# Causal mask of an attention layer: between strips of 64 tokens in spare rows of q and k, within strips by 64-row matmuls

## The chip, the cores and the metric

The kernel runs on one core of a Trainium2 chip. The metric is the time of one execution on the device, in microseconds (us): the median of three runs is 266.3 us, and the three lie between 266.22 and 266.32 us.

## The reference, cut to what matters

Eight sequences of 256 tokens and 256 features go through an attention layer with 16 heads of 16 features, and then through a linear layer with ternary weights, each behind a layer norm and with a residual.

```python
qkv = layernorm(x) @ w_qkv + b_qkv          # split into q, k, v, 16 heads of 16
q = q * cos + rotate_half(q) * sin           # the same for k
logits = q @ k.T / sqrt(16)
logits = where(causal, logits, -9e15)        # causal: lower triangle, 256 x 256
attn = softmax(logits) @ v
x = x + attn @ w_o + b_o
x = x + layernorm(x) @ ternary(weight).T + bias
```

## The kernel before

**Stages.** The program is written out by hand for five engines that wait for each other by semaphores. Each sequence goes through four turns, in which it is called z, a, b and c. In a turn TensorE (PE) works on up to four sequences at once, in the order that the last `turn` function lists: z gets its q and k projections (`qk_project`, L807 and L828), a its v projection, the transposes of q and k to head-major form (`qk_transpose`, L858) and its scores with fills 0 to 3, b the rest of its scores (fills 4 and 5), its transposed scores and the first half of the products with v (`scores_t`, L904, and `values`, L927), and c the rest of these, its output projection and the ternary layer (L946). Three turns fill the pipeline, six run in full (a loop of three rounds with two turns each), two empty it. Each of the other engines has its own `turn` with its own order.

**The scores, and why there are two sets.** Softmax needs each row's maximum. `scores` computes the logits with the query tokens on partitions, only so that VectorE (DVE) can take maxima along the keys (`maxima`, L671). `scores_t` computes them again transposed, already less the maximum, and ScalarE (ACT) takes the exponential (L494). GpSimd (POOL) then zeroes the part above the diagonal (`causal`, L395).

**Operands.** q and k are split into a high and a low part so that three 16-row products in the fast fp32r format give the precision of fp32. A head so takes 48 rows of the contraction (`PROD` = 48), padded to 64 (`ROWS`). Two heads share the 128 partitions of `q_t` and `k_t`: one in rows 0 to 63, one in 64 to 127. Rows 48 and 49 of a head hold ones in k, and in q zeros until the split maximum is written there by a DMA; `scores_t` contracts all 64 rows, `scores` only the first 48. Rows 50 to 63 hold zeros in both. `fill_constants` on POOL sets them once, in `q_parts` and `k_parts`, from which the transposes are made.

**A score fill.** `scores(a, m)` fills both banks of `score_ps`, bank r with the heads of half r. Fills 0 and 1 take the first 128 query tokens against 128 keys, four heads in a bank; fills 2 to 5 take the last 128 query tokens against 256 keys, two heads in a bank. A fill first waits until DVE has read the maxima of the fill before. Then two full-array matmuls (L871), one for each bank, add the mask to the diagonal blocks of 128 x 128: the stationary operand is an identity of 128 rows in bf16, the moving one the triangle of -9e15, once for each head, 512 columns in fills 0 and 1 and 256 in the others. Then come the products of q and k (L877), for each pair of heads one matmul in the upper half of the array's rows and one in the lower:

```python
for dst in score_ps:                                   # L869
    diagonal = dst[:].rearrange("p (h k) -> p h k", k=keys)[:, :, keys - P:keys]
    mm(diagonal, ident_bf[:], mask_bf[:, 0:len(pairs), :], start=True, stop=False, ...)
for i, u in enumerate(pairs):                          # L874
    for r, dst in enumerate(score_ps):
        rows = slice(ROWS * r, ROWS * r + PROD)
```

**Other places that the change touches.** `masks` on DVE makes the bf16 identity and the mask from a constant table (L597 to L599), once, in the first turn, between the two halves of `low_weights`. `qk_project` of the first sequence waits for all of POOL's memsets, `qk_transpose` of the first for the masks. `busy_start` and `busy_end` (L784, L790) are matmuls of zeros that PE does in the first and last turns; nothing reads what they make.

Of the kernel before, what the change touches and what calls it, by code (L numbers as in the profile page):

```python
# [34 lines left out]
F32 = mybir.dt.float32  # L35
F32R = mybir.dt.float32r
BF16 = mybir.dt.bfloat16
# [4 lines left out]
P = 128  # L42
B, S, D = 8, 256, 256
# [5 lines left out]
ROWS = 64  # L49
PROD = 3 * HD  # L50
# [5 lines left out]
EPS = 1e-5  # L56
TERNARY_EPS = 1e-10
MASKED = -9e15

TAB_COS, TAB_SIN = 0, HD  # L60
TAB = HD + 2 * HD
# [67 lines left out]
def layer_kernel(nc, x, w_qkv, b_qkv, w_o, b_o, w_f, b_f, consts, out):  # L129
    ctx = ExitStack()  # L130
    with ctx:
        def sb(name, shape, dt=F32):
            return ctx.enter_context(nc.sbuf_tensor(name, shape, dt))
# [7 lines left out]
        ident = const[:, C_ID:C_MASK]  # L141
        ident_bf = sb("ident_bf", [P, P], BF16)
        ident_r = sb("ident_r", [P, P], F32R)
        mask_bf = sb("mask_bf", [P, 4, P], BF16)
        wqkv = sb("wqkv", [P, C, 3 * D])
        wqk_h = sb("wqk_h", [P, C, QK], F32R)
        wqk_l = sb("wqk_l", [P, C, QK], F32R)
# [219 lines left out]
        def _(pool):  # L367
# [4 lines left out]
            def fill_constants(_):  # L372
# [6 lines left out]
                nc.gpsimd.memset(k_parts[:, :, :, PROD:PROD + 2].bitcast(F32), 1.0).then_inc(memsets, 1)  # L379
                nc.gpsimd.memset(k_parts[:, :, :, PROD + 2:ROWS].bitcast(F32), 0.0).then_inc(memsets, 1)  # L380

            def inverse_deviation(dst, mv, var_sem, step_sem, made_sem, s):

                wait_apart(pool, var_sem, s.count(1, 1), pool_passed)
                nc.gpsimd.tensor_scalar(dst[:, 0], mv[:, :, 1], 1.0, EPS, ALU.mult, ALU.add).then_inc(step_sem, 1)  # L385
                wait(pool, step_sem, s.count(1, 1))
                nc.gpsimd.tensor_tensor(dst[:, 1], dst[:, 0], minus_half[:], ALU.pow).then_inc(made_sem, 1)  # L387
# [156 lines left out]
        def _(dve):  # L544
# [48 lines left out]
            def masks(_):  # L593


                dve.wait_ge(consts_in, 16)
                nc.vector.tensor_copy(ident_bf[:], ident).then_inc(masks_made, 1)  # L597
                nc.vector.tensor_copy(ident_r[:], ident).then_inc(masks_made, 1)
                nc.vector.tensor_copy(mask_bf[:], spread(const[:, C_MASK:C_END], 1, 4)).then_inc(masks_made, 1)  # L599

            def ternary_sum(_):

# [163 lines left out]
        def _(pe):  # L766
# [51 lines left out]
            def qk_project(a, t):  # L818
                if t == 0:
                    if first(a):  # L820
                        pe.wait_ge(bias_made, 2)
                        pe.wait_ge(wl_made, 4)
                        pe.wait_ge(memsets, 10)
                    wait(pe, xnh_made, a.count(1, 1))
                    wait(pe, xnl_made, a.count(1, 1))
                    wait_qkt_of_last(pe, a, 5)
                dst = (a1_ps if t == 0 else a0_ps)[:]
                mm(dst, ones_r[:], bias_rows[:], start=True, stop=False)  # L828
                project(dst, wqk_h, wqk_l, t, start=False).then_inc(qk_ps, 1)
# [9 lines left out]
            def qk_transpose(a, n):  # L839
                if n == 0:  # L840
                    wait(pe, low_made[0], a.count(1, 1))
                    wait(pe, low_made[1], a.count(1, 1))
                    if first(a):
                        pe.wait_ge(masks_made, 3)
                    wait(pe, rope_mul, a.count(2, 2))
                if n == 1:
                    wait(pe, v_made, a.count(1, 1))
                if n == 2 and a.c > 0:
                    wait(pe, max_done, a.count(FILLS, 0))
                if n >= 4:  # L850
                    wait_qkt_evacuated(pe, a, n - 4)
                for i in range(2):
                    u = 2 * (n % 4) + i
                    for t in range(T):
                        parts = (q_parts if n < 4 else k_parts)[:, t, 2 * u:2 * u + 2, :]

                        dst = qkt_banks[n % 4][:, i * S + t * P:i * S + (t + 1) * P]
                        last = nc.tensor.transpose(dst.bitcast(F32R), parts.rearrange("p h n -> p (h n)"), ident_r[:])  # L858
                last.then_inc(qkt_ps, 1)

            def scores(a, m):

                if m == 0:
                    wait_qkt_evacuated(pe, a, 7)
                    wait_qkt_evacuated(pe, a, 5)
                n = 2 * m
                _, t, pairs, keys = score_fill(n)
                wait(pe, max_done, a.count(FILLS, n))
                for dst in score_ps:  # L869
                    diagonal = dst[:].rearrange("p (h k) -> p h k", k=keys)[:, :, keys - P:keys]  # L870
                    mm(diagonal, ident_bf[:], mask_bf[:, 0:len(pairs), :], start=True, stop=False,  # L871
                       skip_group_check=True)

                for i, u in enumerate(pairs):  # L874
                    for r, dst in enumerate(score_ps):
                        rows = slice(ROWS * r, ROWS * r + PROD)
                        last = mm(dst[:, i * keys:(i + 1) * keys], q_t[a.slot][rows, u, t * P:(t + 1) * P],  # L877
                                  k_t[a.slot][rows, u, 0:keys], start=False, stop=u == pairs[-1],
                                  skip_group_check=True)
                        if u == pairs[-1]:  # L880
                            last.then_inc(score_done, 1)
# [179 lines left out]
```

## Time and profile before

| | |
|---|---|
| median of three runs | 266.3 us (266.22 to 266.32) |
| profiled execution, first to last instruction (span) | 263.1 us |
| profiled execution, its own time in full | not listed; the median less the span is 3.2 us |
| PE busy | 227.1 us, 86% of the span |
| PE loading weights (beside the matmuls) | 161.1 us, 61% |
| DVE busy | 181.3 us, 69% |
| ACT busy | 125.6 us, 48% |
| POOL busy | 109.7 us, 42% |
| mean granted TensorE clock | 0.966 of full speed |

The profile is one execution of the program, taken by the hardware. PE stands for matmuls and PEld for loads of the stationary operand, which run beside matmuls. A group of instructions is named by its line of the program, its engine and its operation. The chain is found from the last instruction backwards: each step is followed to what released it, or to the instruction before it on its engine. A matmul's recorded length includes its way through the array, so that neighbours overlap in the record: what one costs is the distance from its start to the next one's.

### The profile page before, as it was taken

The numbers are of one execution on the slowest core, as the hardware profiler recorded it, in microseconds if no ns is written. First come the engines' busy times: TensorE is split into PE (matmuls) and PEld (weight loads), VectorE is DVE, ScalarE is ACT, GpSimd is POOL, SyncE is SP. The second block draws the span as 40 slices with busy tenths as digits, with TensorE's granted clock in tenths as the row PEclk, the third lists the DMA queues.
The fourth block names the chain that finished last, engine by engine and source line by source line (L and its number), as shares of the span: only waits on it lengthen the run. The fifth ranks groups of instructions, "written<-read, shape, count | busy, mean of one in ns | idle before, by whom it ended". The sixth has DMA issues, their size and how long they took to land.

```text
span 263.1 us, 5737 instructions
## 1 busy us (share of the span) xinstructions
PE 227.1 (86%) x1957; PEld 161.1 (61%) x1968; DVE 181.3 (69%) x396; ACT 125.6 (48%) x244; POOL 109.7 (42%) x195
## 2 busy tenths in 40 slices
PE   0486977997999999999999999999999999879874
PEld 0146536754876687668756876687668666545533
DVE  1957776699868786888678777977797778430251
ACT  3515230847363846374637463756475544146100
POOL 2424130268038803870387138613861483076030
PEclk9999985899999999999999999999999999988997
DMA  6950000000000010001000100000000001000101
GB/s 209 280 172 0 2 1 0 5 2 2 2 5 2 1 43 5 2 0 41 4 0 0 42 2 0 10 33 2 0 22 23 0 0 39 10 0 0 42 0 40
DMA packets 6105, 6.88 MB, mean 26 GB/s; under 512 B 427, under 2 KB 5675, under 8 KB 6092
## 3 DMA queue, kind: packets, MB, share of 16 engines
q1 hardware_dynamic: 5804, 5.92, 6.9%
q10 hardware_dynamic: 288, 0.79, 0.8%
q8 instruction: 8, 0.13, 0.2%
q14 instruction: 5, 0.04, 0.1%
HBM read 4.34 MB, written 2.10 MB: 24 GB/s over the span
## 4 chain that ended last, share of the span: by engine, by line
PE 55%; DVE 27%; issue 9%; ACT 3%; POOL 2%; DMA 2%; DVEq 0%; POOLq 0%; ACTq 0%
PE c_ps L946 12%; DVE neg_max L671 9%; PE a_ps L807 8%; PE score_ps L877 7%; PE pv_ps L927 7%; PE score_ps L871 6%; PE scoret_ps L904 4%; PE a_ps L858 3%; DVE xn L547 3%; PE c_ps L773 3%; PE score_ps L858 2%; POOL rstd L387 2%; DVE x L716 2%; DVE stats L553 2%; ACT probs L494 2%
## 5 line engine op out<-in xcount | busy, mean ns | idle before, releaser
L494 ACT ACTIVATE probs<-scoret_ps 128x512 f32<-128x512 f32 x96 | 52.5, 603 | 44.6 <-PE scoret_ps L904 44.5
L671 DVE TENSOR_REDUCE neg_max<-score_ps 128x2 f32<-128x512 f32 (+1 forms) x96 | 61.6, 682 | 12.2 <-PE score_ps L877 12.0
L395 POOL TENSOR_SCALAR_AFFINE_SELECT probs<-probs 128x256 f32<-128x256 f32 (+1 forms) x96 | 46.8, 506 | 18.8 <-ACT probs L494 18.1
L385 POOL TENSOR_SCALAR rstd<-mean_var 128x2 f32<-128x2 f32 x17 | 3.3, 192 | 107.0 <-DVE mean_var L556 107.0
L871 PE MATMUL score_ps<-mask_bf,ident_bf 128*128 128x256 bf16 (+1 forms) x88 | 20.8, 312 | 9.5 <-DVE neg_max L671 7.9
L904 PE MATMUL scoret_ps<-q_t,k_t 64*128 64x256 f32 (+1 forms) x256 | 25.2, 296 | 3.7 <-ACT probs L494 3.6
L877 PE MATMUL score_ps<-k_t,q_t 48*128 48x128 f32 (+1 forms) x256 | 27.3, 312 | 0.0
L877 PEld LDWEIGHTS score_ps<-k_t,q_t 48*128 48x128 f32 x256 | 18.3, 189 | 13.9 <-issue 13.9
L927 PE MATMUL pv_ps<-probs,v 128*32 128x128 f32 (+1 forms) x512 | 26.4, 336 | 0.0
L904 PEld LDWEIGHTS scoret_ps<-q_t,k_t 64*128 64x128 f32 x256 | 18.3, 188 | 9.3 <-ACT probs L494 6.2
L485 ACT CAST q_t<-a_ps 128x512 fp32r<-128x512 f32 x16 | 9.4, 589 | 28.4 <-PE a_ps L858 28.4
L927 PEld LDWEIGHTS pv_ps<-probs,v 128*32 128x32 f32 x512 | 14.0, 111 | 8.8 <-POOL probs L395 0.6
L315 POOL TENSOR_TENSOR roped<-rope_c,rope_s 128x256 f32<-128x256 f32 x18 | 12.8, 733 | 14.1 <-DVE rope_s L642 14.1
L637 DVE TENSOR_TENSOR rope_c<-a_ps,const 128x512 f32<-128x512 f32 x18 | 12.3, 685 | 9.1 <-PE a_ps L807 9.1
L871 PEld LDWEIGHTS score_ps<-mask_bf,ident_bf 128*128 128x128 bf16 x96 | 6.0, 98 | 20.5 <-DVE neg_max L671 17.1
L729 DVE TENSOR_TENSOR xs<-c_ps,x_bias 128x512 f32 (+1 forms) x8 | 5.5, 692 | 16.6 <-PE c_ps L946 16.6
L946 PE MATMUL c_ps<-wf_t,xn_t 128*128 128x256 f32 x64 | 16.9, 411 | 0.0
L476 ACT CAST q_parts<-roped 128x512 fp32r<-128x512 f32 x16 | 10.1, 631 | 14.3 <-POOL roped L315 12.0
L547 DVE TENSOR_SCALAR xn<-xs,mean_var,rstd 128x256 f32 (+1 forms) x18 | 9.0, 541 | 10.6 <-POOL rstd L387 10.6
L512 ACT COPY o_t<-pv_ps 128x512 f32<-128x512 f32 x16 | 9.5, 592 | 14.1 <-PE pv_ps L927 14.1
L807 PE MATMUL a_ps<-wqk_h,xn_h 128*128 128x512 f32 x36 | 16.1, 448 | 0.0
L946 PE MATMUL c_ps<-wo,attn_t 128*128 128x256 f32 x64 | 15.7, 388 | 0.0
(109 smaller groups left out, 471.0 us busy)
## 6 DMA issues: line engine op xcount, KB each, us to landing
xs<-in_L_attn_x SPq DMA_DIRECT2D x8, 256.0 KB, 7.3
out_y<-xs SPq DMA_DIRECT2D x8, 256.0 KB, 2.2
wqkv<-in_L_attn_w_qkv ACTq DMA_DIRECT2D x2, 384.0 KB, 4.7
qkv_bias<-in_L_attn_b_qkv SPq DMA_DIRECT2D x1, 384.0 KB, 7.3
wo<-in_L_attn_w_o SPq DMA_DIRECT2D x1, 256.0 KB, 7.5
wf<-in_L_ffn_weight SPq DMA_DIRECT2D x1, 256.0 KB, 9.0
q_t<-max_t SPq DMA_DIRECT2D x16, 16.0 KB
const<-in_consts SPq DMA_DIRECT2D x1, 176.0 KB, 4.7
```

What stands on the lines that cost most here:

```text
L315: last = eng.tensor_tensor(dst, cos, sin, ALU.add)
L395: nc.gpsimd.affine_select(out=blk, in_=blk, compare_op=ALU.is_ge, fill=0.0, base=0, pattern=[[0, blk.shape[1]], [1, P]], channel_multiplie ...
L494: nc.scalar.activation(probs[n // 6][:, n % 6, :], scoret_ps[n % 2][:], ACT.Exp).then_inc(exp_done, 1)
L547: last = nc.vector.tensor_scalar(dst[:, t], src[t], mv[:, t, 0:1], rs[:, 1, t:t + 1], ALU.subtract, ALU.mult)
L671: nc.vector.tensor_reduce(neg_max[:, t, r, pairs.start:pairs.stop], score_ps[r][:].rearrange("p (h k) -> p h k", k=keys), AX.X, ALU.max, n ...
L807: last = mm(dst, xpart[:, c, toks], wpart[:, c, :], start=start, stop=c == C - 1 and xpart is xn_l)
L858: last = nc.tensor.transpose(dst.bitcast(F32R), parts.rearrange("p h n -> p (h n)"), ident_r[:])
L871: mm(diagonal, ident_bf[:], mask_bf[:, 0:len(pairs), :], start=True, stop=False, skip_group_check=True)
L877: last = mm(dst[:, i * keys:(i + 1) * keys], q_t[a.slot][rows, u, t * P:(t + 1) * P], k_t[a.slot][rows, u, 0:keys], start=False, stop=u == ...
L904: last = mm(dst[:, i * width:(i + 1) * width], k_t[b.slot][rows, u, t * P:(t + 1) * P], q_t[b.slot][rows, u, t * P:S], start=True, stop=True)
L927: last = mm(pv_ps[VW * i:VW * (i + 1), base + t * P:base + S], v[b.slot][:, t, 4 * g + i, :], src, start=t == 0, stop=t == 1)
L946: last = mm(c_ps[:, cols], src_t[:, c, t * P:(t + 1) * P], w[:, c, :], start=c == 0, stop=c == C - 1)
```

## The change

The mask is taken apart by strips of 64 tokens. Between strips, a whole strip of keys is masked for a whole strip of queries. That now comes out of the contraction: rows 50, 51 and 52 of a head (`BELOW` = 50, three rows for four strips) hold ones in q and -2^53 in k such that the product is -2^53 where the key's strip lies behind the query's, and zero elsewhere. POOL writes these rows with six more memsets, behind a wait for its own earlier ones, and the products of q and k contract all 64 rows of a head in place of 48. Within a strip, the triangle is still added by matmuls, now of 64 rows: two for each bank, one for each strip of the diagonal block, with half of the identity, or of an identity with its halves swapped, as the stationary operand. A fill has four such matmuls, of 256 columns in fills 0 and 1 and of 128 in the others, in an order in which the two halves of the array's rows take turns. `masks` on DVE makes the swapped identity and the triangle in four copies in place of one. The last fills' waits, the order of the steps on each engine and the loads from memory stay as they are.

```diff
--- before.py
+++ after.py
@@ -56,6 +56,10 @@
 EPS = 1e-5
 TERNARY_EPS = 1e-10
 MASKED = -9e15
+STRIP = 64
+BELOW = PROD + 2
+STRIP_MASK = -2.0 ** 53
+MEMSETS = 16
 
 TAB_COS, TAB_SIN = 0, HD
 TAB = HD + 2 * HD
@@ -141,7 +145,8 @@
         ident = const[:, C_ID:C_MASK]
         ident_bf = sb("ident_bf", [P, P], BF16)
         ident_r = sb("ident_r", [P, P], F32R)
-        mask_bf = sb("mask_bf", [P, 4, P], BF16)
+        swap_bf = sb("swap_bf", [P, P], BF16)
+        tri_bf = sb("tri_bf", [P, 4, STRIP], BF16)
         wqkv = sb("wqkv", [P, C, 3 * D])
         wqk_h = sb("wqk_h", [P, C, QK], F32R)
         wqk_l = sb("wqk_l", [P, C, QK], F32R)
@@ -379,6 +384,15 @@
                 nc.gpsimd.memset(k_parts[:, :, :, PROD:PROD + 2].bitcast(F32), 1.0).then_inc(memsets, 1)
                 nc.gpsimd.memset(k_parts[:, :, :, PROD + 2:ROWS].bitcast(F32), 0.0).then_inc(memsets, 1)
 
+                pool.wait_ge(memsets, 10)
+                for s in range(S // STRIP - 1):
+                    t, at = divmod(s * STRIP, P)
+                    nc.gpsimd.memset(q_parts[at:at + STRIP, t, :, BELOW + s:BELOW + 3].bitcast(F32),
+                                     1.0).then_inc(memsets, 1)
+                    t, at = divmod((s + 1) * STRIP, P)
+                    nc.gpsimd.memset(k_parts[at:at + STRIP, t, :, BELOW + s:BELOW + s + 1].bitcast(F32),
+                                     STRIP_MASK).then_inc(memsets, 1)
+
             def inverse_deviation(dst, mv, var_sem, step_sem, made_sem, s):
 
                 wait_apart(pool, var_sem, s.count(1, 1), pool_passed)
@@ -596,7 +610,11 @@
                 dve.wait_ge(consts_in, 16)
                 nc.vector.tensor_copy(ident_bf[:], ident).then_inc(masks_made, 1)
                 nc.vector.tensor_copy(ident_r[:], ident).then_inc(masks_made, 1)
-                nc.vector.tensor_copy(mask_bf[:], spread(const[:, C_MASK:C_END], 1, 4)).then_inc(masks_made, 1)
+                for r in range(2):
+                    rows, cols = (slice(STRIP * i, STRIP * (i + 1)) for i in (r, 1 - r))
+                    nc.vector.tensor_copy(swap_bf[:, rows], ident[:, cols]).then_inc(masks_made, 1)
+                    nc.vector.tensor_copy(tri_bf[rows], spread(const[rows, C_MASK + STRIP * r:C_MASK + STRIP * (r + 1)], 1, 4)
+                                          ).then_inc(masks_made, 1)
 
             def ternary_sum(_):
 
@@ -820,7 +838,7 @@
                     if first(a):
                         pe.wait_ge(bias_made, 2)
                         pe.wait_ge(wl_made, 4)
-                        pe.wait_ge(memsets, 10)
+                        pe.wait_ge(memsets, MEMSETS)
                     wait(pe, xnh_made, a.count(1, 1))
                     wait(pe, xnl_made, a.count(1, 1))
                     wait_qkt_of_last(pe, a, 5)
@@ -841,7 +859,7 @@
                     wait(pe, low_made[0], a.count(1, 1))
                     wait(pe, low_made[1], a.count(1, 1))
                     if first(a):
-                        pe.wait_ge(masks_made, 3)
+                        pe.wait_ge(masks_made, 6)
                     wait(pe, rope_mul, a.count(2, 2))
                 if n == 1:
                     wait(pe, v_made, a.count(1, 1))
@@ -866,14 +884,17 @@
                 n = 2 * m
                 _, t, pairs, keys = score_fill(n)
                 wait(pe, max_done, a.count(FILLS, n))
-                for dst in score_ps:
-                    diagonal = dst[:].rearrange("p (h k) -> p h k", k=keys)[:, :, keys - P:keys]
-                    mm(diagonal, ident_bf[:], mask_bf[:, 0:len(pairs), :], start=True, stop=False,
-                       skip_group_check=True)
+                for i in range(2):
+                    for r, dst in enumerate(score_ps):
+                        rows = slice(ROWS * r, ROWS * (r + 1))
+                        at = keys - P + i * STRIP
+                        diagonal = dst[:].rearrange("p (h k) -> p h k", k=keys)[:, :, at:at + STRIP]
+                        mm(diagonal, (ident_bf if i == r else swap_bf)[rows, :], tri_bf[rows, 0:len(pairs), :],
+                           start=i == 0, stop=False, skip_group_check=True)
 
                 for i, u in enumerate(pairs):
                     for r, dst in enumerate(score_ps):
-                        rows = slice(ROWS * r, ROWS * r + PROD)
+                        rows = slice(ROWS * r, ROWS * (r + 1))
                         last = mm(dst[:, i * keys:(i + 1) * keys], q_t[a.slot][rows, u, t * P:(t + 1) * P],
                                   k_t[a.slot][rows, u, 0:keys], start=False, stop=u == pairs[-1],
                                   skip_group_check=True)
```

## Rows read from the trace of the kernel before

**Rows 1.** Windows view, one full turn: length, busy time (and instructions) by engine, clock, DMA.

```profile
131.04:157.03 25.99, 24.81 (x236) 18.39 (x237) 20.51 (x46) 14.82 (x30) 12.82 (x23) 1.00 0.03 11
```

**Rows 2.** Chain of waits, in one full turn: start us, length us, what.

```profile
131.04 0.49 DVE xn L547
131.53 1.21 DVE neg_max L671 x2
...
132.78 0.60 PE score_ps L871 x2
...
144.96 0.39 PE score_ps L871 x2
```

**Rows 3.** Chain of waits, mask steps before the full turns.

```profile
27.65 0.38 PE score_ps L871
...
41.40 0.61 PE score_ps L871 x2
...
66.86 0.34 PE score_ps L871 x2
```

**Rows 4.** Timeline, weight loads: start, length, out<-in, rows*columns, count [idle before <-releaser].

```profile
132.77 0.11 PEld L871 LDWEIGHTS score_ps<-mask_bf,ident_bf 128*128 128x128 bf16 x2 [0.77 <-DVE neg_max L671]
133.31 0.52 PEld L877 LDWEIGHTS score_ps<-k_t,q_t 48*128 48x128 f32 x8 [0.42 <-issue]
133.75 0.30 PEld L904 LDWEIGHTS scoret_ps<-q_t,k_t 64*128 64x128 f32 x4
...
137.68 0.11 PEld L871 LDWEIGHTS score_ps<-mask_bf,ident_bf 128*128 128x128 bf16 x2 [0.20 <-issue]
138.00 0.30 PEld L877 LDWEIGHTS score_ps<-k_t,q_t 48*128 48x128 f32 x4 [0.21 <-issue]
...
142.63 0.18 PEld L871 LDWEIGHTS score_ps<-mask_bf,ident_bf 128*128 128x128 bf16 x2 [0.16 <-DVE neg_max L671]
...
144.96 0.11 PEld L871 LDWEIGHTS score_ps<-mask_bf,ident_bf 128*128 128x128 bf16 x2 [0.27 <-DVE neg_max L671]
```

**Rows 5.** Groups by shape, weight loads: last before the bar busy us, mean ns.

```profile
L877 PEld LDWEIGHTS score_ps<-k_t,q_t 48*128 48x128 f32 x256 | 18.3, 189 | 13.9 <-issue 13.9
...
L807 PEld LDWEIGHTS a_ps<-wqk_h,xn_h 128*128 128x128 f32 x36 | 6.7, 187 | 5.3 <-issue 4.5
...
L871 PEld LDWEIGHTS score_ps<-mask_bf,ident_bf 128*128 128x128 bf16 x96 | 6.0, 98 | 20.5 <-DVE neg_max L671 17.1 <-issue 1.7 <-ACT k_t L485 0.5
```

**Rows 6.** Timeline, DVE, fills 4 and 5 of a full turn.

```profile
143.02 0.69 DVE L729 TENSOR_TENSOR xs<-c_ps,x_bias 128x512 f32 x1 [0.44 <-PE c_ps L946]
143.63 1.28 DVE L671 TENSOR_REDUCE neg_max<-score_ps 128x2 f32<-128x512 f32 x2
...
145.82 1.29 DVE L671 TENSOR_REDUCE neg_max<-score_ps 128x2 f32<-128x512 f32 x2 [0.24 <-PE score_ps L877]
```

**Rows 7.** Timeline, DVE, first turn.

```profile
7.03 3.08 DVE L547 TENSOR_SCALAR xn<-xs,mean_var,rstd 128x256 f32<-128x256 f32 x2 [1.10 <-POOL rstd L387]
...
10.85 0.21 DVE L598 CAST ident_r<-const 128x128 fp32r<-128x128 f32 x1
10.98 0.41 DVE L599 CAST mask_bf<-const 128x512 bf16<-128x512 f32 x1
11.32 0.74 DVE L568 TENSOR_TENSOR wqk_l<-wqkv,wqk_h 128x256 fp32r<-128x256 f32 x2
```

**Rows 8.** Timeline, POOL, the last memsets of the first turn.

```profile
9.10 0.14 POOL L379 MEMSET k_parts<- 128x64 f32 x1
9.19 0.47 POOL L380 MEMSET k_parts<- 128x448 f32 x1
```

**Rows 9.** Windows view, three stretches: columns as in rows 1.

```profile
37.10:47.40 10.30, 8.60 (x43) 6.10 (x43) 6.47 (x15) 2.07 (x5) 0.12 (x1) 0.50 0.00 0
...
61.00:65.00 4.00, 2.71 (x34) 1.53 (x26) 4.00 (x7) 4.00 (x9) 3.38 (x6) 1.00 0.01 2
153.00:157.00 4.00, 3.56 (x35) 2.61 (x36) 3.29 (x8) 2.89 (x6) 1.29 (x4) 1.00 0.00 0
```

## The prediction, made before the changed kernel ran

> **What bounds the kernel now.** I read the windows view first. A full turn lasts 25.99 us; PE has matmuls under way for 24.81 of them and DVE works for 20.51 [rows 1]. Both are close enough to the length for either to matter, so the averages settle nothing and the chain decides. The chain changes between the two engines several times in a turn: DVE takes the maxima of fill 0, then PE runs the mask step and the products of fill 1 and much more, down to fill 5 [rows 2]. The mask step (L871) is in the chain of each full turn at fills 1, 2, 3, 4 and 5, of which rows 2 shows the first and the last. Before the full turns it stands there eight times: at four-head fills at 27.65, 30.74 and 50.69 us, at two-head fills at 36.29, 38.87, 41.40, 64.59 and 66.86 us [rows 3]. So shorter mask steps shorten the run, unless something next to them in time takes their place.
>
> **What a mask step costs.** The weight loads show it best, since a load's start says when the array was free for it. From the mask's loads to the first load of the products it takes 133.31 - 132.77 = 0.54 us with four heads and 138.00 - 137.68 = 0.32 us with two [rows 4]. The first streams 2 x 512 columns, the second 2 x 256, so 512 columns cost 0.22 us, and 0.10 us remain that do not depend on the columns. The loads of the products sit idle for 0.42 and 0.21 us before they start: they are not pulled ahead under the mask's matmuls. Between two steps that both use the halves they are: the eight loads of fill 1 begin at 133.31 us and the next step's at 133.75 us [rows 4]. That is 0.11 us for two loads with their matmuls, one in each half, without a gap at the change of step. I take the 0.10 us for the price of going from the undivided array to halves.
>
> **What the new step costs.** Four matmuls of 64 rows, two and two side by side, with 256 columns each in a four-head fill and 128 in a two-head one: in time the columns of two, so 0.22 or 0.11 us. The next loads can go under the second pair, so that only the first pair's stream (0.11 or 0.055 us) and the visible part of the first loads lie ahead of them, and the 0.10 us go, because the products use the same halves. What the trace does not show is a bf16 load of 64 rows. The nearest rows: a bf16 load of 128 rows takes 98 ns, an fp32 one 189 ns with 48 rows and 187 with 128 [rows 5], so that rows do not matter and the type does. Two of the mask's loads stand within 0.11 us, overlapping, and what they show outside the streams is at most the 0.10 us above. I take 0.02 to 0.03 us for it. Then the product's loads come 0.14 us after the mask's in place of 0.54, and 0.08 in place of 0.32: **0.40 us less with four heads, 0.24 with two**. At the low end the new pairs cost what fp32 pairs cost, 0.11 us each, and the product's loads follow at 0.22 us: 0.32 and 0.10 us less. At the high end the whole step vanishes, 0.54 and 0.32; its streams keep it from that. A loss is a rival, below.
>
> **Where it lies on the path.** In a full turn:
> - Fill 0 gives nothing. Its maxima come last in a row of DVE work, behind the second normalise [rows 2], long after its products are done.
> - Fill 1 gives 0.40: PE had been waiting for DVE (0.77 us [rows 4]) and runs from there on.
> - Fills 2 and 3 give 0.24 each. DVE waits for the products of fill 2; through fill 3 PE reaches the ternary layer (L946) earlier.
> - Fill 4 gives nothing, though it is in the chain. The next mask step at 144.96 us waits for DVE [rows 4], and DVE's maxima of fill 4 start at 143.63 us right behind the output (L729), which waited 0.44 us for L946 [rows 6]. So L946, not the mask, sets fill 5. The 64-row step also starts later there, as it follows a full-array one: the price of 0.10 us moves to this place, where DVE hides it.
> - Fill 5 gives 0.24, just as much as DVE idles before its maxima (0.24 us [rows 6]).
>
> That is 0.40 + 3 x 0.24 = 1.12 us a turn, for six sequences 6.7 us. The eight earlier steps give 3 x 0.40 + 5 x 0.24 = 2.4 us, and 0.2 more for the two at half clock (at 41.40 the step lasts 0.61 us [rows 3]). Together 9.3 us.
>
> Products over 64 rows in place of 48 cost nothing: the loads of 64 rows stand in the same 0.11 us for a pair [rows 4].
>
> **What it adds at the start.** DVE's path to the first projection is unbroken, so its copies count in full. Spacing is 0.13 us for a copy of 128 elements and 0.34 us for 512 [rows 7], that is 0.06 us and 0.055 us for 100 elements. The four new copies (two of 64, two of 256) give about 0.6 us in place of 0.34, and up to 0.9 without overlap: +0.3 to +0.6, I take +0.4. POOL's six memsets have 16 to 48 elements; one of 64 takes 0.09 us to the next [rows 8], so with the wait they add some 0.4 us to a series that ended at 9.65 us. The two normalises on DVE fill 3.08 us, up to 10.11 [rows 7], while that series runs; in a full turn these take up 0.49 us of the chain [rows 2]. So DVE seems to be locked out while POOL writes. The new wait stops POOL between the old memsets and the new, where DVE can get in. I take +0.1, with 0 and +0.45 as ends. The start adds 0.5 us.
>
> The Trainium skill (SBUF — State Buffer, Who interferes with whom) says that a DVE instruction in a two-port mode and a GpSimd instruction exclude each other, and that the first to issue holds the port for the whole instruction. The 3.08 us agree; by that rule the result is 0.1 us better than my sum if DVE issues first at the wait, and 0.35 us worse if POOL does.
>
> **The sum.** 9.3 - 0.5 = 8.8 us. The profiled execution's span becomes 263.1 - 8.8 = 254.3 us. The median lies 3.2 us above the span; I leave that as it is and predict **257.5 us**. No change can be told from one of 0.2%, 0.5 us.
>
> **The rivals.**
> - *The loads are not hidden*: each pair costs 0.11 us as in fp32. For it: no row has such loads. Against: type and columns are those of the 98 ns load. It gives 6 x (0.32 + 3 x 0.10) + 3 x 0.32 + 5 x 0.10 = 5.2 us, less 0.5: 261.6 us. With the start at its worst, 262.1.
> - *DVE takes over*: the fills 3 and 5 bring nothing, as DVE is late there by a little more than I read. For it: it is busy for 20.51 of 25.99 us and already sets fill 5. Against: its 0.24 and 0.44 us of idle time [rows 6]. It gives 8.8 - 6 x 0.48 = 5.9 us less: 260.4 us.
> - *The halves do not run side by side, so the change does not do what it says*: each of the four matmuls takes the 0.11 us of a pair. Then a two-head step is 0.44 us in place of 0.32 and a four-head step 0.44 in place of 0.54; a turn loses 3 x 0.12 - 0.10 = 0.26 us. Six of them, 0.3 for the eight early steps and 0.5 at the start make 2.4 us: 268.7 us. It turns to a loss where one matmul takes over 0.08 us. Against: the products' loads, 0.055 us each [rows 4]. The Trainium skill (TensorE: Matmul & The Clock Gate, Back-to-back issue gap) gives about 81 ns for each of a stream of load and matmul with 128 columns. By that figure, an estimate, four take 0.32 us, two-head steps save nothing and the result is near 265.5 us; the 0.055 us here speak against it.
> - *The clock falls in the full turns*. The mask's columns are work that nobody needs, but PE is busy with them. The thinnest place is around fill 0, where PE is busy for 3.56 of 4.00 us, and would lose some 0.3. The clock was at half speed once before, from 37.1 to 47.4 us [rows 9]. With PE busy for 8.60 us there, such a stretch costs up to 4.3 us; from the third fall in six turns on the run is slower than before: 257.5 + 3 x 4.3 = 270.4 us. Against: from 61 to 65 us PE was busy for 2.71 of 4.00 us and the clock stayed full [rows 9].
>
> **How the numbers follow.** My forecast has 0.64. Loads not hidden have 0.12 and DVE 0.12. Halves one after the other have 0.04, the clock 0.06, of which half is one or two falls with a smaller gain; no measurable change, by the 81 ns or by an unlooked-for wait, has 0.02. The forecast's own range is 255.3 to 259: below it stand a start at its low ends, and an early half-clock stretch that ends sooner by a third (8.60 / 2 / 3 = 1.4 us), as the work around it moves. The range of 8 in 10 takes in the first two rivals: 255.3 to 262.1 us. Faster has 0.64 + 0.24 + 0.03 = 0.91, the same 0.02, slower 0.04 + 0.03 = 0.07.
>
> **What would show it.** In the profile of the changed kernel: from the mask's loads to the product's 0.14 and 0.08 us, 0.22 for both if the loads are not hidden, over 0.3 if the halves take turns. A full turn of about 24.9 us in place of 25.99. At the start the first projection about 0.5 us later. If fill 5's mask step waits for DVE longer than now, or DVE no longer idles before the maxima of fill 5, DVE has taken over. A granted clock of 0.5 in any full turn would make the prediction wrong, as would mask steps as short as forecast in turns that stay at 26 us.

## The result, and the profile after

The changed kernel takes 259.17 us (257.99 to 261.43, four runs), against 266.31 us (266.22 to 266.46) for the kernel before, run beside it: a ratio of 0.9744, interval 0.9692 to 0.9796. More runs of both came with the experiments: 17 of the changed kernel, the first four among them, have a median of 258.9 us and lie between 255.2 and 263.7; 64 further ones of the kernel before have a median of 266.45 us and lie between 262.9 and 269.5. So both spread by 1 to 2% to either side; that the first four runs of the kernel before lay within 0.24 us of each other was chance, and the 0.2% by which the prediction wanted to tell changes apart is far too fine for single medians.

| | before | after |
|---|---|---|
| median of the first runs | 266.3 us | 259.2 us |
| profiled execution, span | 263.1 us | 257.6 us |
| profiled execution, its own time | not listed | 259.46 us |
| PE busy | 227.1 us, 86% | 217.2 us, 84% |
| DVE busy | 181.3 us, 69% | 179.2 us, 70% |
| chain: PE, DVE | 55%, 27% | 47%, 32% |
| mean granted clock | 0.966 | 0.973 |

The windows view of the changed kernel, from the mask step of fill 0 in one full turn to that in the next (columns as in [rows 1]), and three stretches at half clock:

```profile
125.50:150.44 24.94, 23.53 (x250) 18.34 (x248) 20.05 (x46) 14.87 (x30) 12.85 (x22) 1.00 0.03 12
...
25.00:28.30 3.30, 2.99 (x20) 2.80 (x19) 1.85 (x6) 0.91 (x2) 0.19 (x1) 0.50 0.00 0
...
229.80:236.50 6.70, 6.50 (x46) 4.34 (x39) 0.00 (x0) 3.97 (x8) 3.75 (x7) 0.50 0.01 2
...
250.30:253.60 3.30, 3.30 (x10) 2.35 (x9) 0.00 (x0) 0.26 (x1) 0.00 (x0) 0.50 0.00 0
```

Full turns alternate between 24.95 and 24.86 us; from the first fill 0 (75.69 us) to the sixth (200.23) it is 24.91 us a turn, 26.05 in the kernel before. The clock is at its upper level, 2.4 GHz, through all full turns and at 1.2 GHz in pieces of the first and last stages, as before the change [rows 9], but in other pieces.

The timeline of the weight loads, at fill 1 (four heads) and fill 2 (two heads) of a full turn, as in [rows 4]:

```profile
129.86 0.09 PEld L892 LDWEIGHTS score_ps<-tri_bf,ident_bf 64*128 64x128 bf16 x1 [0.79 <-DVE neg_max L689]
129.87 0.11 PEld L892 LDWEIGHTS score_ps<-tri_bf,swap_bf 64*128 64x128 bf16 x2
129.88 0.10 PEld L892 LDWEIGHTS score_ps<-tri_bf,ident_bf 64*128 64x128 bf16 x1
129.99 0.53 PEld L898 LDWEIGHTS score_ps<-k_t,q_t 64*128 64x128 f32 x8
...
134.37 0.09 PEld L892 LDWEIGHTS score_ps<-tri_bf,ident_bf 64*128 64x128 bf16 x1 [0.20 <-issue]
...
134.44 0.30 PEld L898 LDWEIGHTS score_ps<-k_t,q_t 64*128 64x128 f32 x4
```

The products' loads follow the mask's by 0.126 us with four heads and 0.072 with two, within 0.002 us in every fill at full clock; before it was 0.54 and 0.32 [rows 4], and 0.39 at fill 4. They no longer sit idle behind the mask, and the mask's loads take 0.09 us.

DVE around fills 4 and 5 of the same turn, as in [rows 6]:

```profile
139.23 0.69 DVE L747 TENSOR_TENSOR xs<-c_ps,x_bias 128x512 f32 x1 [0.66 <-PE c_ps L967]
139.84 1.28 DVE L689 TENSOR_REDUCE neg_max<-score_ps 128x2 f32<-128x512 f32 x2
...
141.37 0.42 DVE L328 TENSOR_TENSOR k_parts<-roped,k_parts 128x256 fp32r<-128x256 f32 x1
141.79 1.29 DVE L689 TENSOR_REDUCE neg_max<-score_ps 128x2 f32<-128x512 f32 x2
```

DVE idles longer ahead of the output (0.66 us, 0.44 before) and not at all ahead of the maxima of fill 5, where it idled 0.24 us [rows 6]: PE and DVE are level at this place now. The chain of waits of the same turn shows where PE's share went:

```profile
128.61 1.21 DVE neg_max L689 x2
...
129.87 0.39 PE score_ps L892 x4
...
134.44 0.22 PE score_ps L892 x4
...
136.33 0.29 PE score_ps L892 x4
...
140.44 0.69 DVE neg_max L689
...
141.18 0.28 PE score_ps L892 x4
```

Fills 1, 2, 3 and 5 are still in the chain with their shorter mask steps; fill 4's is gone from it.

### The profile page after: what moved, and what is told of

It reads as the page before. It is cut to its first block, busy times and chain, and to the rows that moved or that the text cites. A ratio compares the mean times of both kernels' runs of the same rounds, so it can differ in the third digit from the quotient of the medians.

```text
span 257.6 us, 5946 instructions
## 1 busy us (share of the span) xinstructions
PE 217.2 (84%) x2061; PEld 160.9 (62%) x2064; DVE 179.2 (70%) x399; ACT 125.3 (49%) x244; POOL 110.8 (43%) x201
## 4 chain that ended last, share of the span: by engine, by line
PE 47%; DVE 32%; issue 10%; ACT 4%; POOL 3%; DMA 2%; DVEq 1%; POOLq 0%; ACTq 0%
DVE neg_max L689 13%; PE c_ps L967 13%; PE a_ps L825 8%; PE score_ps L898 4%; PE scoret_ps L925 4%; PE pv_ps L948 4%; PE score_ps L892 3%; DVE xn L561 3%; PE a_ps L876 3%; PE c_ps L791 3%; POOL rstd L401 2%; DVE x L734 2%; DVE stats L567 2%; ACT probs L508 2%; DMA xs<-in_L_attn_x 2%
## 5 line engine op out<-in xcount | busy, mean ns | idle before, releaser
L409 POOL TENSOR_SCALAR_AFFINE_SELECT probs<-probs 128x256 f32<-128x256 f32 (+1 forms) x96 | 48.1, 520 | 14.8 <-ACT probs L508 14.0
L925 PE MATMUL scoret_ps<-q_t,k_t 64*128 64x256 f32 (+1 forms) x256 | 26.4, 306 | 6.7 <-ACT probs L508 6.6
L898 PE MATMUL score_ps<-k_t,q_t 64*128 64x128 f32 (+1 forms) x256 | 25.6, 299 | 0.0
L892 PE MATMUL score_ps<-tri_bf,ident_bf 64*128 64x128 bf16 (+1 forms) x96 | 15.4, 239 | 9.6 <-DVE neg_max L689 8.1
L892 PEld LDWEIGHTS score_ps<-tri_bf,ident_bf 64*128 64x128 bf16 x96 | 5.5, 94 | 23.0 <-DVE neg_max L689 17.7
L967 PE MATMUL c_ps<-wf_t,xn_t 128*128 128x256 f32 x64 | 18.5, 440 | 0.0
L898 PEld LDWEIGHTS score_ps<-k_t,q_t 64*128 64x128 f32 x256 | 18.0, 188 | 0.2
L967 PEld LDWEIGHTS c_ps<-wf_t,xn_t 128*128 128x128 f32 x64 | 13.6, 221 | 3.5 <-ACT xn_t L521 0.3
## 6 DMA issues: line engine op xcount, KB each, us to landing
xs<-in_L_attn_x SPq DMA_DIRECT2D x8, 256.0 KB, 7.8
out_y<-xs SPq DMA_DIRECT2D x8, 256.0 KB, 2.2
wo<-in_L_attn_w_o SPq DMA_DIRECT2D x1, 256.0 KB, 6.8
wf<-in_L_ffn_weight SPq DMA_DIRECT2D x1, 256.0 KB, 7.3
```

Source lines behind the costliest of these rows:

```text
L409: nc.gpsimd.affine_select(out=blk, in_=blk, compare_op=ALU.is_ge, fill=0.0, base=0, pattern=[[0, blk.shape[1]], [1, P]], channel_multiplie ...
L892: mm(diagonal, (ident_bf if i == r else swap_bf)[rows, :], tri_bf[rows, 0:len(pairs), :], start=i == 0, stop=False, skip_group_check=True)
L925: last = mm(dst[:, i * width:(i + 1) * width], k_t[b.slot][rows, u, t * P:(t + 1) * P], q_t[b.slot][rows, u, t * P:S], start=True, stop=True)
L967: last = mm(c_ps[:, cols], src_t[:, c, t * P:(t + 1) * P], w[:, c, :], start=c == 0, stop=c == C - 1)
```

## The experiments

**How far the kernels spread.** After the first result the theories were that the change's new start sets the clock of the early stages (S), that the pace of later stages does (P), or that neither does and the kernel before would spread as well (N). The two kernels as they are:

> The kernel before, run as an experiment, so that each run shows its own span and clock. Theories S and P: all runs within 0.5 us of 266.3 us, the clock the same to 0.01. Theory N: a spread of 2 us or more, as in the changed kernel.

> The changed kernel once more, to see its runs one by one. Its four runs so far lie between 257.99 and 261.43 us, while the four of before lie within 0.24 us. Theory S (the start): the first projection now starts some 0.6 us later, after the zero matmuls in front of it have ended, and with it the clock of the first stages differs from run to run. Theory P (the pace): the shorter mask steps shift the later stages, and the clock there differs. Theory N: chance, before would do the same. All three expect a spread of 2 us or more here, with a high granted clock in the short runs; the runs with a clock over 0.99 should lie near 258 us.

The kernel before took 262.9 to 268.3 us in twelve runs (ratio to its own companion runs 0.998, 0.9939 to 1.0021), the changed one 255.5 to 263.7 in six (0.972, 0.9661 to 0.978). N holds. What differs between executions is where the clock is low. The first projection shows it: in the profiled execution of the first result its matmuls are 0.43 us apart, in this one 0.23 to 0.24 us, from the same start; the two groups below are the timeline of PE in the one and in the other. The clock's own record begins only at 18.1 us in the one and at 13.5 us in the other, both times at 2.4 GHz; the level ahead of that is read from these distances.

```profile
14.35 0.76 PE L846 MATMUL a_ps<-bias_rows,ones_r 33*128 33x512 f32 x1 [1.23 <-DVE xn_l L727]
...
16.06 0.63 PE L825 MATMUL a_ps<-wqk_h,xn_l 128*128 128x512 f32 x1
16.49 0.63 PE L825 MATMUL a_ps<-wqk_h,xn_h 128*128 128x512 f32 x1
```

```profile
14.31 0.47 PE L846 MATMUL a_ps<-bias_rows,ones_r 33*128 33x512 f32 x1 [1.23 <-DVE xn_l L727]
...
15.28 0.39 PE L825 MATMUL a_ps<-wqk_h,xn_l 128*128 128x512 f32 x1
15.52 0.40 PE L825 MATMUL a_ps<-wqk_h,xn_h 128*128 128x512 f32 x1
```

The first mask step of the program so comes at 31.08 us in the one and at 28.04 in the other, by the same program. From here on I compare stretches of the traces that have the same clock, and take times for the sign.

**The start alone.** The kernel before, with the change's six memsets and four copies; its own mask is copied later, where DVE has time.

```diff
+                pool.wait_ge(memsets, 10)
+                for s in range(S // STRIP - 1):
...
+                    nc.vector.tensor_copy(swap_bf[:, rows], ident[:, cols]).then_inc(masks_made, 1)
...
-                        pe.wait_ge(memsets, 10)
+                        pe.wait_ge(memsets, 16)
```

> The kernel before with the start of the change alone: the six memsets behind their wait and the four copies in place of one. The full-array mask steps stay, their mask is copied later, where DVE waits for PE. Without a change of clock, 266.3 + 0.4 to 0.6 = 266.7 to 266.9 us. Theory S: the runs spread by 2 us or more, the first projection partly at half clock, and the median is 267.5 us or more. Theory P: the spread stays below 0.5 us and the median is near 266.8 us.

266.9 us against 266.3, ratio 1.0026 (0.9989 to 1.0063). Three of its runs have a mean clock of 0.992, with spans of 262.6 to 262.8 us; the kernel before has 262.0 to 262.4 where its clock is 0.991 to 0.993. So the start costs 0.2 to 0.8 us at a like clock. Its own median, 0.6 us above that of the runs beside it, is no more than these spreads can tell.

**What in the mask step saved the time: the halves or the columns.** The same four matmuls over halves, but each over the whole diagonal block, so that they stream the columns of the full-array mask (A: leaving the undivided array was what cost; B: the columns were). The wider triangles are made later in the first turn.

```diff
-                        diagonal = dst[:].rearrange(...)[:, :, at:at + STRIP]
+                        diagonal = dst[:].rearrange(...)[:, :, keys - P:keys]
                         mm(diagonal, (ident_bf if i == r else swap_bf)[rows, :],
-                           tri_bf[rows, 0:len(pairs), :],
+                           wide_bf[i][rows, 0:len(pairs), :],
```

> The changed kernel, but each of the four 64-row matmuls streams all 128 columns of its diagonal block (a triangle and zeros), so that a step has as many columns in time as in the kernel before and the halves alone are new. Theory A (going from the whole array to halves is what cost time): the products' first loads come 0.23 us after the mask's in a four-head fill and 0.13 us in a two-head one, the products themselves start about 0.20 us earlier than before in every fill, and a full turn takes 26.04 - 4 x 0.20 = 25.2 us. Theory B (the columns are what cost time): the gap of 0.1 us is still there, in another place, the products start at most 0.1 us earlier, and a full turn takes 25.6 us or more. The changed kernel has 24.93 us.

Its weight loads, at the same fills, and its full turn (windows view):

```profile
129.35 0.09 PEld L909 LDWEIGHTS score_ps<-wide_bf,ident_bf 64*128 64x128 bf16 x1 [0.81 <-DVE neg_max L706]
...
129.58 0.63 PEld L915 LDWEIGHTS score_ps<-k_t,q_t 64*128 64x128 f32 x8
134.06 0.09 PEld L909 LDWEIGHTS score_ps<-wide_bf,ident_bf 64*128 64x128 bf16 x1 [0.20 <-issue]
...
134.19 0.30 PEld L915 LDWEIGHTS score_ps<-k_t,q_t 64*128 64x128 f32 x4
```

```profile
124.97:150.28 25.31, 24.09 (x250) 18.64 (x250) 20.08 (x46) 14.89 (x30) 12.96 (x22) 1.00 0.03 12
```

0.23 and 0.126 us, a turn of 25.26 us in the mean: A. Of the 1.14 us a turn, 0.79 come from using halves throughout, 0.35 from half the columns. The 0.79 hold two things that this run does not separate: the price for leaving the undivided array is gone, and the products' loads go ahead under the second pair. The run takes 259.98 us, ratio 0.981 (0.9749 to 0.9871).

**Does the order of the four matter?** Both matmuls of the upper half first, then both of the lower:

```diff
-                for i in range(2):
-                    for r, dst in enumerate(score_ps):
+                for r, dst in enumerate(score_ps):
+                    for i in range(2):
```

> The four triangle matmuls of a fill in another order: both of the first bank (upper half of the array's rows), then both of the second (lower half), in place of halves that take turns. Theory H (two matmuls run side by side only if neighbours in the order use different halves): three streams in place of two, and the products' loads behind two streams in place of one: 0.23 us after the mask's loads with four heads and 0.125 with two, where the change has 0.126 and 0.072. A full turn gets 0.107 + 3 x 0.053 = 0.27 us longer, 25.18 us against 24.91, and the run 1.5 to 2 us. Rival G (a matmul of 64 rows takes half the time whichever half it uses, or the array pairs the four in any order): 0.126 and 0.072, a turn of 24.91 us.

The timeline of PE at fill 0, four heads:

```profile
126.47 0.28 PE L892 MATMUL score_ps<-tri_bf,ident_bf 64*128 64x256 bf16 x1
126.47 0.38 PE L892 MATMUL score_ps<-tri_bf,swap_bf 64*128 64x256 bf16 x2
126.59 0.27 PE L892 MATMUL score_ps<-tri_bf,ident_bf 64*128 64x256 bf16 x1
```

Two start at 126.47 and two 0.12 us later (the row of two holds one of each), as in the changed kernel. The products' loads follow after 0.126 and 0.072 us, a turn takes 24.90 us, the run 258.4 us: G, not H. The four take the time of two streams in either order. The records do not say which half a matmul used, so which of G's two readings holds stays open.

**The mask copies off DVE's path.** They go behind the low part of the first tokens, to where DVE waits for the first projection:

```diff
-                do(first(z), masks)
                 do(first(z), low_weights, 1)
                 do(first(z), low_bias)
                 do(z, xn_low)
+                do(first(z), masks)
```

> The change, with VectorE's mask copies moved behind the low part of the first normalised tokens. The copies stood at 10.80 to 11.90 us, ahead of the first projection; VectorE waits for that projection from 14.17 to 16.42 us, which is where they go. Theory D (VectorE's path to the first projection is unbroken, so the copies count in full there): the first projection starts 0.8 to 1.1 us earlier and so does all that follows; 258 us where the change had 259, if the clock's state allows it. Rival T (the low part waits for TensorE's transposes next): 0.3 us or less. Rival N: the clock in the first 50 and the last 40 us moves the time by more than that either way, and only the trace shows the gain.

The timeline of DVE in its first turn:

```profile
12.33 0.69 DVE L727 TENSOR_TENSOR xn_l<-a_ps,xn_h 128x512 fp32r<-128x512 f32 x1
...
13.72 0.29 DVE L616 CAST tri_bf<-const 64x256 bf16<-64x256 f32 x1
15.48 0.69 DVE L655 TENSOR_TENSOR rope_c<-a_ps,const 128x512 f32<-128x512 f32 x1 [1.46 <-PE a_ps L825]
```

The first projection starts at 13.17 us in place of 14.31, and the first mask step at 27.09 in place of 28.04 (both with the clock up early): D, 0.95 us. In the times it is lost: 258.2 us, in which the clock decides (N). One of four runs took 302.4 us at a mean clock of 0.66; I ran the kernel again, and the changed one too, to see whether that belongs to them:

> The change with late mask copies once more, in more runs: is the one of 302.4 us at a mean clock of 0.66 its own? Theory E (with these copies gone from the start the full turns come at a moment at which their clock can fall for good): at least one more run at a clock under 0.94. Rival O (an accident of that run): all at 0.945 or more, and a median of 255 to 258.5 us, 0.5 to 1 us under the change's.

> The changed kernel again, in more runs. One of four runs of the change with late mask copies took 302.4 us at a mean clock of 0.66, and its full turns are those of the change. Theory E (the change has left TensorE so little spare work in the full turns that their clock can fall, if rarely): among some ten runs at least one with a clock under 0.94. Rival O (the one long run had another cause): all between 255 and 264 us, at 0.945 or more.

Nothing like it came back (lowest clocks 0.959 and 0.953; medians 258.9 us, 0.4 above the range expected, and 255.8 us, ratios 0.9696, 0.9621 to 0.9771, and 0.9595, 0.9526 to 0.9664). Its cause stays open.

**No triangles.** What does the rest of the mask step still cost? The four matmuls are left out, and the products start the accumulation:

```diff
-                        mm(diagonal, (ident_bf if i == r else swap_bf)[rows, :], tri_bf[rows, 0:len(pairs), :],
-                           start=i == 0, stop=False, skip_group_check=True)
...
-                                  k_t[a.slot][rows, u, 0:keys], start=False, stop=u == pairs[-1],
+                                  k_t[a.slot][rows, u, 0:keys], start=u == pairs[0], stop=u == pairs[-1],
```

> The change without its triangle matmuls: the maxima then cover up to 63 later tokens of the row's own strip, so that part of the mask is left out. It asks what the rest of the mask step still costs. Theory V (VectorE is level with TensorE at fill 5 by now: before its maxima it idled 0.24 us and no longer does): fills 1, 2 and 3 give their 0.126, 0.072 and 0.072 us, fill 5 nothing: a turn of 24.64 us in place of 24.91, and 257 us. Rival P (TensorE still sets all four places): 24.57 us. Rival X (something else has already taken over): 24.9 us, nothing gained.

**No mask at all in the scores.** The same edit on the kernel before, without the mask's copies:

> The kernel before, without any mask in the scores that the maxima are taken from (the mask on the probabilities stays), products over 48 rows, and without the copies of mask and bf16 identity on VectorE. The mask of the maxima is what is left out; a larger subtracted number leaves a softmax the same as long as its exponentials don't underflow. Theory V: the full turn is that of the change without triangles, 24.64 us; the start is 0.47 us shorter than before's; 255.5 to 256.5 us, less than either kernel. Rival R (64 rows in the products cost something after all): its turn is clearly shorter than that of the change without triangles, 0.05 us or more. Rival X: 24.9 us, and 258 us.

The windows view of three full turns, first without triangles, then without any mask:

```profile
73.70:98.43 24.73, 23.17 (x226) 17.84 (x225) 19.98 (x46) 14.87 (x30) 12.79 (x22) 1.00 0.04 14
98.43:123.06 24.63, 23.18 (x226) 17.84 (x224) 19.81 (x46) 14.89 (x30) 12.79 (x22) 1.00 0.04 13
123.06:150.44 27.38, 26.17 (x226) 19.95 (x224) 20.08 (x46) 14.87 (x30) 12.89 (x22) 0.88 0.03 11
```

```profile
98.14:122.78 24.64, 23.19 (x226) 17.84 (x224) 19.80 (x46) 14.90 (x30) 12.79 (x22) 1.00 0.04 13
122.78:150.15 27.37, 26.16 (x226) 19.96 (x225) 20.08 (x46) 14.88 (x30) 12.86 (x22) 0.88 0.03 11
...
125.80:132.50 6.70, 6.70 (x26) 4.74 (x25) 3.88 (x9) 1.33 (x3) 4.88 (x7) 0.50 0.00 0
```

At full clock both take 24.68 to 24.69 us a turn: close to V, 0.23 us less than the change, and the same for products over 48 and over 64 rows (not R). But here the clock falls within full turns, which it did in no profiled execution of the changed kernel or the one before. A turn with a fall takes 2.7 us more, and the runs come out at 261.6 us (255.4 to 272.5) where 257 was expected, and at 261.8 us (258.9 to 267.4; ratio 0.9827, 0.9699 to 0.9955) where 255.5 to 256.5 was: less work, and no less time than the change.

**Work that nobody needs, put where PE waits.** Three matmuls of zeros behind the products of fill 0, one ahead of fill 1, in the kernel without mask and in the change with late copies:

```diff
+            def keep_busy(_, dst, n):
+                for _ in range(n):
+                    mm(dst[:], zeros_bf[:, 0:P], zeros_bf[:], start=True, stop=True)
...
                 do(a, scores, 0)
+                do(b, keep_busy, a1_ps, 3)
...
                 do(z, qk_project, 0)
+                do(b, keep_busy, a0_ps, 1)
```

> The kernel without any mask in the scores, with four matmuls of zeros (512 columns each) in a turn where TensorE waits anyway: three behind the products of fill 0, where it idles 0.95 us for ScalarE's exponentials, and one ahead of fill 1, where it idles 0.4 to 0.5 us for VectorE's maxima. Without the mask the granted clock fell to half in two of the six full turns of the profiled run. Theory K (it fell because TensorE had too little to do there; the mask's matmuls were work that kept it up): the clock stays full in all full turns, these last 24.7 us each, and the run 254 to 257 us. Rival F (the zeros cost more than the waits hide): turns of 24.9 us or more. Rival C (what TensorE does there has no part in it): falls in the full turns as before, and 259 to 267 us.

> The change with the mask copies behind the low part of the tokens, as in the earlier run, and with the same four matmuls of zeros in a turn. Theory K: the full turns stay at 24.91 us at full clock, now in every run, and the start is 0.95 us earlier than the change's: 257 to 258.5 us. Rival F: turns of 25.1 us or more. Rival C: single runs that are tens of us longer at a low clock, like the one of 302 us of the earlier kernel.

The windows view of two full turns without mask, with the zeros:

```profile
102.09:126.74 24.65, 24.18 (x231) 18.15 (x229) 19.80 (x46) 14.91 (x30) 12.80 (x22) 1.00 0.04 13
126.74:151.47 24.73, 24.18 (x230) 18.14 (x228) 19.97 (x46) 14.88 (x30) 12.78 (x22) 1.00 0.03 12
```

PE is busy for 24.18 in place of 23.19 us, the turn is as long as without the zeros, and the clock stays full from 68.6 us to the end of the full turns: no F, and K as far as one profiled execution tells. One of the six runs without mask still had a mean clock of 0.941, at 261.9 us; where its clock fell isn't recorded. The times: 255.4 us without mask (251.8 to 261.9; ratio 0.9551, 0.9476 to 0.9626), against 261.8 without the zeros; 257.3 us for the change with late copies (256.0 to 258.1; ratio 0.9645, 0.959 to 0.97), all six at a mean clock of 0.978 to 0.992, with turns of 24.91 us as without the zeros. The kernel without mask is so the quickest by its median and by its best run, though its interval overlaps with the changed kernel's beside it (0.9526 to 0.9664). It rests on an assumption: it subtracts the maximum over masked keys too, which leaves a softmax the same only while no row's visible logits lie so far below it that their exponentials underflow.

## Why the prediction was right

257.5 us were forecast within 255.3 to 262.1, and 259.2 came, just above the forecast's own range of 255.3 to 259: its mechanism held, but the gain is smaller than its 8.8 us. The mean span of these 17 and 64 runs went from 264.2 to 256.7 us, 7.5 us less. Step by step:

| term | forecast | measured at equal clock |
|---|---|---|
| mask step to products | 0.14 and 0.08 us | 0.126 and 0.072 us |
| full turn | 24.9 us | 24.91 us |
| six sequences in full turns | -6.7 us | -6.8 us |
| eight early steps | -2.4 (-2.6 with the half clock) | -1.66 us |
| start | +0.5 us | +0.5 us |
| sum | -8.8 us | -8.0 us |

- *The cost of the new step* was right, and so was its reason (the halves experiment). That fill 4's mask step starts later behind a full-array one showed as well: its loads start 0.31 us behind the start of the last ternary matmul in place of 0.14, hidden behind DVE.
- *Where it lies on the path* was right for the full turns. Fill 0 gave nothing: its products finish 0.4 us earlier and PE then waits for ScalarE that much longer (1.36 us to the next loads, 0.94 before). Fill 5 gave just what DVE's idle time allowed. From fill 0 of the first of the six sequences to fill 5 of the last it was 146.69 us and is 140.13; the last step itself gives 0.25 more.
- *The eight early steps were mis-sized*, the step of the prediction that failed: "3 x 0.40 + 5 x 0.24 = 2.4 us". Measured from the first mask step (30.92 us in the start-only kernel, 31.08 after) to fill 0 of the third sequence (77.19 and 75.69) it is 46.27 and 44.61 us, all at full clock. The three four-head steps gave 0.12 us together in place of 1.2; the two-head ones, with those not counted, 1.54 in place of 1.2. The weight loads of the first one show why, in the start-only kernel with the old mask and in the changed one:

```profile
30.91 0.11 PEld L894 LDWEIGHTS score_ps<-mask_bf,ident_bf 128*128 128x128 bf16 x2 [0.50 <-ACT k_t L499]
31.45 0.52 PEld L900 LDWEIGHTS score_ps<-k_t,q_t 48*128 48x128 f32 x8 [0.42 <-issue]
32.15 0.18 PEld L851 LDWEIGHTS a_ps<-bias_rows,ones_r 33*128 33x128 f32 x1 [0.17 <-issue]
```

```profile
31.21 0.52 PEld L898 LDWEIGHTS score_ps<-k_t,q_t 64*128 64x128 f32 x8
32.31 0.18 PEld L846 LDWEIGHTS a_ps<-bias_rows,ones_r 33*128 33x128 f32 x1 [0.58 <-issue]
```

```profile
31.55 0.69 DVE L727 TENSOR_TENSOR xn_l<-a_ps,xn_h 128x512 fp32r<-128x512 f32 x1 [1.09 <-ACT xn_h L513]
```

  The next projection needs DVE's low part of the tokens (third group, the changed kernel), which ends at 32.24 us however early the products are done; PE's idle time ahead of it grew from 0.17 to 0.58 us. The trace of the kernel before had this already: its low part on DVE, the projection's load on PEld, and the chain at the same place.

```profile
27.89 0.69 DVE L709 TENSOR_TENSOR xn_l<-a_ps,xn_h 128x512 fp32r<-128x512 f32 x1 [0.86 <-ACT xn_h L499]
28.65 0.18 PEld L828 LDWEIGHTS a_ps<-bias_rows,ones_r 33*128 33x128 f32 x1 [0.17 <-issue]
```

```profile
28.03 0.59 PE score_ps L877 x8
28.62 0.06 issue
28.68 0.47 PE a_ps L828
```

  The load comes 0.07 us behind the low part's end (28.58 us), as it does in the start-only kernel and in the changed one, and PE had idled 0.17 us ahead of it. So PE was waiting for DVE here before the change. The chain led through the mask step all the same, since it names nobody for that wait ("issue"), and the prediction looked for late arrivals in the full turns only. In the second sequence the low part is in the way again: the maxima of fill 0 start right behind it, at 51.62 us.
- *The start* was right: in the second profiled execution of the changed kernel the first projection comes at 14.31 us (13.71 before), and 0.09 us of the difference lie ahead of the normalises. The copies behind the identities take 0.84 us in place of 0.34 (11.06 to 11.90 us), 0.1 more than forecast. The two normalises take 3.08 us as before, from 7.12 us on, so the new memsets cost nothing where 0.1 was taken. The Trainium skill (SBUF — State Buffer, Who interferes with whom) allowed both outcomes; by its result the trace agrees with the one in which DVE issues first at POOL's wait. The second normalise, beside which the new memsets stand, takes 0.40 us in both kernels; which of the two engines issued first the records don't show.
- *The rest, 0.5 us* between 8.0 and the 7.5 of the mean spans, is less than spans between 253.3 and 261.8 us can tell. The spread comes with the clock in the first and last stages, where the prediction kept the pattern of the kernel before. After fill 5 of the last sequence the first profiled execution took 41.7 us, 11 of them at half clock; the second took 39.4, 5 of them at half clock. What decides in which execution the clock falls there stays open, so that the median came within 1.7 us of the forecast is in part luck.
- *Two loose terms* changed nothing. The 3.2 us joined the span of one execution to the median of others; where a run lists both, they are 1.7 to 2.9 us apart, but the forecast is 266.3 - 8.8 either way. And the two terms named for the forecast's low end come to 1.6 us, 255.9 and not 255.3.
- *The rivals*: the loads are hidden (0.126, not 0.22 us). DVE did not take over, but is level at fill 5. The four matmuls take the time of two: in a two-head fill the first pair and the next lie 0.07 us apart, so that the rival of four in a row is out. The Trainium skill (TensorE: Matmul & The Clock Gate, Back-to-back issue gap) led to an estimate near 265.5 us with 81 ns for each matmul; the trace does not agree, with 0.07 us for two. (With its 0.32 us in the nine four-head steps that counted, the sum would have been 264.8 us.) The clock stayed full in the full turns of the changed kernel, but fell in those of the two kernels without triangles or mask.

## What to carry to other kernels

A small full-array matmul between matmuls on halves of the array costs more than its columns: here 0.79 of the 1.14 us a turn came from doing the same work in the halves. A step that stands in the chain is worth only as much as the next late arrival at the same place leaves, so look for that arrival at every place and not only in the stage that repeats, and above all where the chain says "issue" behind an idle engine. And work taken off TensorE can be taken back by its clock: compare the granted clock of the same stretch first. Where it fell, zeros put into a wait added nothing to the turn here, and it held in the one execution that was profiled.

## What the runs showed of the hardware

- Four matmuls of 64 rows start as two pairs 0.12 us apart (256 columns) in either program order.
- A fp32 load of 64 rows takes 188 ns, of 48 rows 189 [rows 5], and a bf16 load of 64 rows 94 ns, of 128 rows 98 [rows 5]: rows cost nothing, the type does.
- One and the same program ran for 255.5 to 263.7 us in six runs on one chip: where in the first 60 and the last 40 us the clock is at 1.2 GHz differs from execution to execution.
- Without the mask's matmuls the clock fell to 1.2 GHz in the middle of full turns, which it did in no profiled execution with them; with zeros in PE's waits in their place it stayed at 2.4 GHz in the one that was profiled.
